# One-hots shared by two engines, expert counts in one scan, gate stores from two queues, features sent out by GpSimd's queue

**Profiler page.** The page is one execution under the profiler, slowest core; times in us unless marked ns, Lnnn a source line. Parts: engine busy times, 40 slices in busy tenths (PEclk is TensorE's granted clock), DMA queues, the critical chain, the costliest instruction groups (busy, mean ns, idle before and its releaser), DMA issues. The chain is left out here.

```text
span 2217.9 us, 39416 instructions
## 1 busy us (share of the span) xinstructions
PE 1807.9 (82%) x9682; PEld 1359.1 (61%) x9694; DVE 1409.0 (64%) x2906; ACT 957.4 (43%) x2786; POOL 1164.2 (52%) x1184
## 2 busy tenths in 40 slices
PE   5199999485697496397999999999979589999991
PEld 3055444132375363155777777777756479999991
DVE  6255333131376554546888888888866578888884
ACT  0200000000012221026777777777732479999980
POOL 5776777777353164307777777777710033333310
PEclk9995999797899598697999999999998689999996
DMA  9994452333302196237777777777722076666646
GB/s 370 402 274 96 109 130 65 85 85 81 80 1 62 30 293 200 93 92 197 203 199 203 200 202 200 199 202 200 200 69 89 15 269 233 221 240 227 225 167 185
DMA packets 161589, 371.00 MB, mean 167 GB/s; under 512 B 65859, under 2 KB 101438, under 8 KB 145994
## 3 DMA queue, kind: packets, MB, share of 16 engines
q0 software_dynamic: 60656, 149.74, 23.6%
q1 hardware_dynamic: 78662, 158.30, 20.9%
q10 hardware_dynamic: 22120, 61.21, 10.5%
HBM read 285.13 MB, written 84.01 MB: 166 GB/s over the span
## 5 line engine op out<-in xcount | busy, mean ns | idle before, releaser
L352 POOL DMA_INDIRECT adj_dram<-ga_row,ga_to x416 | 399.6, 961 | 153.8 <-issue 119.4
L632 PE MATMUL bank<-ga_adj,h 125*128 125x512 f32 (+1 forms) x700 | 290.8, 565 | 85.8 <-issue 85.4
L522 DVE TENSOR_TENSOR sideT<-sideT,bank 128x512 f32<-128x512 f32 (+1 forms) x196 | 119.1, 620 | 268.9 <-PE bank L632 268.9
L632 PEld LDWEIGHTS bank<-ga_adj,h 125*128 125x128 f32 x700 | 130.2, 196 | 237.7 <-issue 237.2
L1935 PE MATMUL bank<-af_wv,af_hot 128*125 128x264 f32 x928 | 255.0, 397 | 21.7 <-issue 15.8
L771 ACT ACTIVATE gc_low<-gc_emb 125x512 f32<-125x512 f32 x25 | 15.8, 630 | 554.7 <-DVE gc_emb L706 554.7
L1421 PE MATMUL bank<-m1e_xT,m1e_w 128*128 128x256 f32 x1536 | 229.6, 286 | 0.3 <-ACT m1e_hid L1467 0.2
L1440 PE MATMUL bank<-m1e_w,m1e_hid 128*128 128x256 f32 x1536 | 224.7, 283 | 0.0
L1901 POOL DMA_INDIRECT x<-kv_dram,step_src x180 | 187.8, 1043 | 54.8 <-issue 54.8
L1901 POOL DMA_INDIRECT h<-kv_dram,step_src x170 | 177.6, 1045 | 51.8 <-issue 51.8
L1421 PEld LDWEIGHTS bank<-m1e_xT,m1e_w 128*128 128x128 f32 x1536 | 203.8, 193 | 0.8 <-ACT m1e_hid L1467 0.4
(11 more groups left out here) (387 smaller groups left out, 3711.4 us busy)
## 6 DMA issues: line engine op xcount, KB each, us to landing
adj_dram<-zero SPq DMA_DIRECT2D x25, 1562.5 KB, 17.1
ga_adj<-adj_dram ACTq DMA_DIRECT2D x25, 1367.2 KB
m1e_w2raw<-in_m_w SPq DMA_DIRECT2D x32, 1028.0 KB, 7.4
h<-in_m_w SPq DMA_DIRECT2D x32, 1024.0 KB, 5.4
m0e_w<-in_m_w SPq DMA_DIRECT2D x56, 192.5 KB, 3.8
m_back_dram<-m0e_y ACTq DMA_DIRECT2D x56, 128.0 KB, 3.6
adj_dram<-ga_row,ga_to POOLq DMA_INDIRECT x416, 5.8
kv_dram<-pq_kv SPq DMA_DIRECT2D x25, 224.0 KB
```

The lines of the kernel that those rows point to most:

```text
L352: pool.indirect_dma_start(s.adj_dram, bass.IndirectOffsetOnAxis(to[:, b:b + 1], 0), total[:, b:b + 1], None).then_inc(landed[k], 16)
L522: v.tensor_tensor(here, here, bank, ALU.add).then_inc(added, 1)
L632: last = nc.tensor.matmul(s.bank[u % BANKS][:, 0:b - a], stat, adj[0:rows, j % SLOTS_A, a:b], start=(j == lo), stop=(j == hi - 1))
```

**Starting point.**

| what | value |
|---|---|
| median of 3 runs | 2216.39 us (2213.25 to 2216.76) |
| profiled execution | 2219.59 us, span 2217.9 us |
| mean granted TensorE clock | 0.908 |
| TensorE busy | 1807.9 us (82%) |
| VectorE busy | 1409.0 us (64%) |
| ScalarE busy | 957.4 us (43%) |
| GpSimd busy | 1164.2 us (52%) |

**Computes.**

```python
x = x + gnn0(layernorm(x))                       # 53125 edges
# first expert layer
logits = xf @ router_w.T + router_b              # 32 experts
idx = argmax(logits, axis=-1)
h = relu(einsum('nd,ndh->nh', xf, W1[idx]) + b1[idx])
x = x + relu(einsum('nh,nhd->nd', h, W2[idx]) + b2[idx])
x = x + attention(layernorm(x))                  # 8 heads over the edges
# second expert layer
gate_scores = einsum('bsd,ed->bse', x, Wg) + bg  # 8 experts
topk_scores, topk_idx = top_k(gate_scores, 2)
...
x = x + sum_e combine[e] * (relu(x @ W1[e].T + b1[e]) @ W2[e].T + b2[e])
```

**Change tried.** In `gate_scores` each tile is stored in two parts by rows, 0 to 111 and 112 to 124: before, SyncE issues both; after, ScalarE issues the first. In `choose` the counts of the experts come from one scan over the order (expert, tile), with a table of flags that stops the sum at each expert's first tile, in place of one scan for each expert; GpSimd fills the table. Every third piece (index 1, 4, 7) gets its low one-hot by one comparison on VectorE, the others by two passes on ScalarE as before. The stores of `x` to `x_away` move from SyncE in `gather_back` to GpSimd in `project_qkv`, behind its memset.

```diff
@@ -882,6 +882,7 @@
             sem(nm) for nm in ("ld", "pl", "h", "tr", "cp", "sc", "kp"))
         stored = [sem(f"st{k}") for k in range(RING)]
         scale_link, var_ok, std_ok, warm_ok = (sem(nm) for nm in ("sl", "vr", "sd", "wm"))
+        cut = split_rows()[0][1]
         block = c.enter_context(nc.Block())
         @block.sync
         def _(sp):
@@ -897,8 +898,7 @@
 
             def stores(q, k, loop):
                 sp.wait_ge(h_in, done(q, RING))
-                for a, b in split_rows():
-                    sp.dma_start(m.h_dram[ds(q * P + a, b - a), :], h_slot[a:b, k, :]).then_inc(stored[k], 16)
+                sp.dma_start(m.h_dram[ds(q * P + cut, P - cut), :], h_slot[cut:P, k, :]).then_inc(stored[k], 16)
 
             for k in range(RING):
                 sp.sem_inc(stored[k], 32)
@@ -955,6 +955,10 @@
 
         @block.scalar
         def _(act):
+            def stores(q, k, loop):
+                act.wait_ge(h_in, done(q, RING))
+                act.dma_start(m.h_dram[ds(q * P, cut), :], h_slot[0:cut, k, :]).then_inc(stored[k], 16)
+
             row_sqrt(nc, s, act, var_ok, std_ok)
             act.sem_inc(copied, RING)
 
@@ -964,7 +968,7 @@
                 nc.scalar.copy(h_t[:, k, :, 0:P], s.bank[k][:, 0:KC * P].rearrange("p (k t) -> p k t", k=KC)
                                ).then_inc(copied, 1)
 
-            stages(act, NT, [(0, copies)])
+            stages(act, NT, [(0, stores), (0, copies)])
 
 
 def choose(nc, s, m):
@@ -984,7 +988,9 @@
         before = sb("before", [P, P])
         all_ = sb("all", [P, P])
         in_tile = sb("intile", [P, W])
-        totals = sb("totals", [P, W])
+        totals = sb("totals", [P, EX, NT])
+        counted = sb("counted", [P, EX, NT])
+        going_on = sb("goingon", [P, EX, NT])
         run = sb("run", [P, W])
         pos = sb("pos", [P, W])
         steps_ = sb("steps", [P, J])
@@ -1007,16 +1013,22 @@
         of_slot = sb("ofslot", [P, SLOTS, GN, V, TS])
         unused = sb("unused", [128, 2, TS])
         none = sb("none", [128, V, TS])
-        split_ok, apart_ok, place_ok, slots_ok, put = (sem(nm) for nm in ("sp", "ap", "ph", "sl", "pu"))
+        split_ok, apart_ok, place_ok, own_place_ok, slots_ok, put, flag_ok = (
+            sem(nm) for nm in ("sp", "ap", "ph", "op", "sl", "pu", "fl"))
         made, link_s, chosen, ranked, gap_ok, exp_ok = (sem(nm) for nm in ("md", "lk", "ch", "rk", "gp", "ex"))
         block = c.enter_context(nc.Block())
-        cuts = [(a, min(a + 400, W)) for a in range(0, W, 400)]
+        cuts = [(a, min(a + 512, W)) for a in range(0, W, 512)]
 
         def tiles_of(ap):
             return ap.rearrange("p (n e) -> p n e", e=EX)
 
+        on_vector = [i for i in range(len(pieces)) if i % 3 == 1]
+
         @block.gpsimd
         def _(pool):
+            pool.memset(going_on[:, :, :], 1.0).then_inc(flag_ok, 1)
+            pool.wait_ge(flag_ok, 1)
+            pool.memset(going_on[:, :, 0], 0.0).then_inc(flag_ok, 1)
             pool.iota(ex_no[:, :], [[0, NT], [1, EX]], base=0, channel_multiplier=0,
                       allow_small_or_imprecise_dtypes=True).then_inc(made, 1)
             pool.iota(steps_[:, :], [[m.rows, J]], base=0, channel_multiplier=0,
@@ -1079,15 +1091,17 @@
             link(v.tensor_copy(run[:, :], chosen_rows))
             v.tensor_copy(cand[:, 0:1], cand[:, 0:1]).then_inc(chosen, 1)
             dve.wait_ge(ranked, 1)
+            by_tile = totals[:, :, :].rearrange("p e n -> p n e")
             for i, (a, b) in enumerate(cuts):
                 v.tensor_copy(in_tile[:, a:b], s.bank[i][0:P, 0:b - a])
-                link(v.tensor_copy(totals[:, a:b], s.bank[2 + i][0:P, 0:b - a]))
-            link(v.memset(pos[:, :], 1.0))
-            for e in range(EX):
-                ins = v.tensor_tensor_scan(run[:, e::EX], pos[:, e::EX], totals[:, e::EX], 0.0, ALU.mult, ALU.add)
-            link(ins)
-
-            counts = run[:, (NT - 1) * EX:NT * EX]
+                v.tensor_copy(by_tile[:, a // EX:b // EX, :], tiles_of(s.bank[2 + i][0:P, 0:b - a]))
+            link(v.memset(pos[:, 0:EX], 1.0))
+            dve.wait_ge(flag_ok, 2)
+
+            link(v.tensor_tensor_scan(counted[:, :, :].rearrange("p e n -> p (e n)"),
+                                      going_on[:, :, :].rearrange("p e n -> p (e n)"),
+                                      totals[:, :, :].rearrange("p e n -> p (e n)"), 0.0, ALU.mult, ALU.add))
+            counts = counted[:, :, NT - 1]
             link(v.tensor_tensor(over[:, :, :], counts.to_broadcast([P, EX, J]),
                                  steps_[:, :].unsqueeze(1).broadcast_to([P, EX, J]), ALU.is_gt))
             link(v.tensor_reduce(need[:, :], over[:, :, :], AX.X, ALU.add))
@@ -1095,7 +1109,7 @@
             link(v.tensor_tensor(base[:, :], ends[:, :], need[:, :], ALU.subtract))
             link(v.tensor_scalar_mul(base[:, :], base[:, :], float(m.rows)))
 
-            link(v.tensor_tensor(pos[:, :], run[:, :], totals[:, :], ALU.subtract))
+            link(v.tensor_tensor(tiles_of(pos[:, :]), counted[:, :, :].rearrange("p e n -> p n e"), by_tile, ALU.subtract))
             link(v.tensor_tensor(pos[:, :], pos[:, :], in_tile[:, :], ALU.add))
             link(v.tensor_tensor(tiles_of(pos[:, :]), tiles_of(pos[:, :]),
                                  base[:, :].unsqueeze(1).broadcast_to([P, NT, EX]), ALU.add))
@@ -1124,6 +1138,9 @@
                                                  in1=vals[:, k, n0 + n, :].to_broadcast([P, V, TS]),
                                                  op0=ALU.is_equal, op1=ALU.mult)
                 ins.then_inc(slots_ok, 1)
+                if i in on_vector:
+                    v.tensor_tensor(place_hot[:, i % SLOTS, :, :], s.col[0:P, 0:128].unsqueeze(1).broadcast_to([P, GN, 128]),
+                                    low[:, k, n0:n0 + GN].to_broadcast([P, GN, 128]), ALU.is_equal).then_inc(own_place_ok, 1)
 
             link(v.tensor_tensor(passed[:, :, :], tile_no[:, :].to_broadcast([1, m.tiles, EX]),
                                  ends[0:1, :].unsqueeze(1).broadcast_to([1, m.tiles, EX]), ALU.is_ge))
@@ -1147,17 +1164,19 @@
                 act.wait_ge(gap_ok, 1)
                 nc.scalar.activation(gap[:, :], gap[:, :], ACT.Exp).then_inc(exp_ok, 1)
             act.wait_ge(split_ok, 1)
-            for i, (k, n0) in enumerate(pieces):
-                if i >= SLOTS:
-                    act.wait_ge(place_ok, i - SLOTS + 1)
+            on_scalar = [i for i in range(len(pieces)) if i not in on_vector]
+            for at, i in enumerate(on_scalar):
+                k, n0 = pieces[i]
+                if at >= SLOTS:
+                    act.wait_ge(place_ok, at - SLOTS + 1)
                 for n in range(GN):
-                    ins = nc.scalar.activation(apart[:, i % SLOTS, n, :], s.col[0:P, :], ACT.Abs,
+                    ins = nc.scalar.activation(apart[:, at % SLOTS, n, :], s.col[0:P, :], ACT.Abs,
                                                bias=low[:, k, n0 + n:n0 + n + 1], scale=-1.0)
                 ins.then_inc(apart_ok, 1)
-                act.wait_ge(apart_ok, i + 1)
+                act.wait_ge(apart_ok, at + 1)
                 if i >= SLOTS:
                     act.wait_ge(put, i - SLOTS + 1)
-                nc.scalar.activation(place_hot[:, i % SLOTS, :, :], apart[:, i % SLOTS, :, :], ACT.Relu, bias=1.0, scale=-1.0
+                nc.scalar.activation(place_hot[:, i % SLOTS, :, :], apart[:, at % SLOTS, :, :], ACT.Relu, bias=1.0, scale=-1.0
                                      ).then_inc(place_ok, 1)
 
         @block.tensor
@@ -1168,7 +1187,10 @@
                 last = nc.tensor.matmul(s.bank[2 + i][0:P, 0:b - a], all_[:, :], run[:, a:b], start=True, stop=True)
             last.then_inc(ranked, 1)
             for i, (k, n0) in enumerate(pieces):
-                pe.wait_ge(place_ok, i + 1)
+                if i in on_vector:
+                    pe.wait_ge(own_place_ok, on_vector.index(i) + 1)
+                else:
+                    pe.wait_ge(place_ok, i + 1 - sum(o < i for o in on_vector))
                 pe.wait_ge(slots_ok, i + 1)
                 for n in range(GN):
                     last = nc.tensor.matmul(s.bank[4][:, 0:V * TS], place_hot[:, i % SLOTS, n, :],
@@ -1598,8 +1620,8 @@
         arrived = [c.enter_context(count(nc, f"{m.name}b_in{r}")) for r in range(RING)]
         added = c.enter_context(count(nc, f"{m.name}b_added"))
         stats_ok = c.enter_context(count(nc, f"{m.name}b_stats"))
-        x_out, w_in, lasts_tr, early, tabs_ok = (
-            c.enter_context(count(nc, f"{m.name}b_" + nm)) for nm in ("xo", "wi", "lt", "ea", "tb"))
+        w_in, lasts_tr, early, tabs_ok = (
+            c.enter_context(count(nc, f"{m.name}b_" + nm)) for nm in ("wi", "lt", "ea", "tb"))
         NR = STEPS * G
         beyond = c.enter_context(nc.sbuf_tensor(f"{m.name}b_beyond", [128, NR], F32))
```

(9 more changed lines are left out.)

**Outcome.** Faster: a run takes 1.3% less time than it did.

| what | before | after |
|---|---|---|
| median | 2214.82 us (2213.0 to 2216.76, 4 runs) | 2186.55 us (2184.03 to 2188.81, 4 runs) |
| ratio | 1 | 0.9871, 95% interval 0.9855 to 0.9886 |
| profiled execution | 2219.59 us, span 2217.9 us | 2184.03 us, span 2182.3 us |
| mean granted clock | 0.908 | 0.917 |

A forecast was written before the change was run, and what follows sets the result against it. The prediction took the last wait of short serial stages, each closed by a barrier, as the bound. Its terms, -6 - 2 - 3 + 1.3 - 0.5, made about 10 us less: 2206 us, between 2199 and 2213.

The forecast's parts named there:

- gate stores: In the gates, the stores of each tile shared between two queues: 0.5 us gained.
- feature copy: End of the gather stage: with the stores of `x` moved into the next stage, that stage starts about 6 us earlier.
- Counts of the experts: In the choices, one scan of about 2 us for 32 taking 3.80; with smaller memset, 2.5 and 0.5 us saved.
- GpSimd's flags: In the choices, filling the flag table ahead of the chain VectorE waits for costs about 1.0 and 0.5 us.
- One-hots shared with VectorE: In the choices: first layer gains nothing and VectorE's tail comes 0.8 us later; second layer gains 3 us.
- The way to slower that was feared: Gate: ScalarE's issues delay copies, TensorE drops to 1.2 GHz, 0.4 us per tile; key and value stores slow: 2222 us; slower 0.03.

**Why the prediction was too small.**

The direction was right and the size was not: 10 us were forecast and 28.3 measured. The main cause of the gain is the gate stores. With a tile's two stores issued by two queues, and not both by SyncE, the two gates lost about 12 us, and the prediction had given this 0.5. A second term, the feature copy, had the right wait but only 6 of its 10 us.

- **Gate stores, forecast 0.5 us, measured about 12.** This is the step that failed. The prediction put 0.5 us in its sum with no row behind it, and spoke of these stores otherwise only as a danger, that ScalarE's issues might delay its copies. The limit that it left out was SyncE's issuing: in the first gate SyncE issued 50 stores, 0.55 us from one to the next in the steady stretch, waited for VectorE once, and ran 3.5 us behind at the end, so that VectorE began a tile only every 1.08 us; with the issues shared a tile takes 0.92. VectorE's own waits hide this, as they are named after TensorE (6.8 us) more than after a store's landing (4.2 us). With both stores put back on SyncE and the rest as changed, the kernel took 2196.01 us, against the changed kernel's 2186.55 (by their ratios to the kernel before, 0.9927 - 0.9871, or 12.4 us); the gate change alone took the kernel before from 2214.83 to 2202.31. A single store of 112 rows a tile, all from SyncE, ran as fast as the two queues, 2186.5 us: the number of issues on a queue counts, not the second queue. The Trainium skill, "DMA: Bandwidth & Descriptors", section "Issuing engines are not separate DMA queues", says that issuing from several engines saves only the issuing time; these runs agree, and here that time was the pace.
- **The second gate's clock.** The profile before showed it at 0.50 (1.2 GHz) for most of the stage and the profile after at 1.00 (2.4 GHz), which makes that gate's 10.4 us between the traces look like one thing. It is two: with both stores on SyncE again at full clock 6 us came back, and the other 4.4 are the clock's in that one execution. In the kernel before with one more matmul a tile in that gate, to keep TensorE busier, the profile showed a clock near 1.00, and the median moved by nothing that can be measured (ratio 0.9995, 0.9986 to 1.0005). What drops the clock in some executions is open.
- **Feature copy, forecast 6 us, measured about 10.** The wait for the last store of `x` to land was right: VectorE's gap at the stage's end fell from 8.08 to 2.03 us. The size was not, as the prediction missed that these stores and the gathered rows are moved at the same time. With the stores issued in the gather stage and waited for only in the next, the gather stage still took 43.9 us against 37.5 without them, and with the wait 49.5: 6.4 us of contention beside 5.6 for the wait. From issue to landing a gather took 4.6 us (median) with the stores beside it and 2.8 without. Put back whole, the stores brought the kernel to 2197.21 us (by the ratios, 9.7 us more). The stores without the wait gave 2189.99 us, an interval that overlaps the changed kernel's, so the two parts are read from the traces.
- **Counts of the experts.** One scan of 800 elements took 1.82 us for 32 short ones in 3.80, as estimated, and GpSimd's flags put its tables 0.9 and 0.4 us later, as estimated. Not counted were the strides: in the first layer 0.6 us more in the copies and 0.7 in the subtraction, half of what the scan and the smaller memset saved. Of the 2.2 us that the first layer's choice lost, 0.9 is a shorter wait for the matmuls of the counts (5.60 to 4.68 us), which ranged from 4.50 to 5.79 in the other traces with the one scan, so part of it is a swing. In all traces that choice took 40.2 to 42.0 us with the one scan and 42.9 to 43.2 without.
- **One-hots shared with VectorE, forecast 3 us gained in the second layer against 0.8 lost in the first.** The traces with and without sharing show 3.3 and 0.7; the medians alone (2189.27 us without, 2186.55 with, intervals overlapping) don't settle it.
- **The way to slower that was feared, ScalarE's issues thinning TensorE out in the gate, or slower key and value stores.** Neither came: the second gate's clock was 1.00, and the stage of queries, keys and values took 83.6 to 85.3 us in the six traces with the feature stores in it, against 84.1 to 84.7 in the four with the stores in the stage ahead and waited for there.

The sum by runs, about 12 for the gates and 10 for the features, leaves some 6 for the choices, near what their stages lost between the traces (2.2 and 4.0). The 35.6 us between the traces hold two swings beside: 3.0 us in a graph layer that wasn't touched, and the clock.

**What to carry to other kernels.**

Count the issues of a queue as one counts an engine's instructions: if the queue hardly ever waits for what it stores, and its last issue trails the producer, its issuing is the pace of the stage, whatever the waits of the other engines are named after. Stores that nobody needs soon are best taken out of a stage that lives on gathers; here their wait at the barrier was only half of what they cost (5.6 of 12.0 us). And before a difference between two traces is called the change's, see by the medians whether it is there in most executions.

**What the runs showed of the hardware that was not expected.**

A store in a loop with register addresses costs its queue more than the record of its issue: 0.317 us recorded, 0.55 us from one to the next. Stores of 125 rows from SyncE kept to a 32.8% share of 16 transfer engines, near 5/16, and were slower than one of 112 and one of 13 rows a tile (2206.71 against 2196.01 us); stores of 112 rows alone reached 42.6%. Stores of `x` in the stage of the gathers took a gather from a median of 2.7 to 2.8 us to 4.6 to 4.9 between issue and landing, in every trace. On VectorE an operation of two f32 sources read in steps of 100 bytes took 1.67 us where the plain one took 0.99.
